# One output projection block and one x2 chain for batch 0, and high query parts on ScalarE

**Trace summary.** How to read it: one execution, slowest core, us unless ns; L and a number is a source line. 1 busy time by engine, 2 the same in 40 slices (tenths; PEclk the granted TensorE clock), 3 DMA queues, 4 the chain that set the end, 5 groups by cost and what they waited for, 6 DMA issues and landing times. The chain is left out here.

```text
span 109.7 us, 2260 instructions
## 1 busy us (share of the span) xinstructions
PE 102.5 (93%) x843; PEld 70.9 (65%) x843; DVE 88.8 (81%) x219; ACT 74.2 (68%) x112; POOL 26.2 (24%) x42
## 2 busy tenths in 40 slices
PE   6999999998999999999999999999999999999930
PEld 6846567756755654766544453453879998999820
DVE  0737995898888999999899999997978995637482
ACT  3233999949688988898888998999723422434620
POOL 4004943857208100640000035210302030200000
PEclk9999999999999999999999999999999999999998
DMA  3999999999931970079000000000095000020002
GB/s 88 274 277 345 282 412 409 311 307 231 226 56 34 205 152 0 0 149 185 6 0 0 6 0 0 0 0 6 3 179 108 6 0 0 0 96 0 6 0 96
DMA packets 8058, 12.22 MB, mean 111 GB/s; under 512 B 880, under 2 KB 5360, under 8 KB 8048
## 3 DMA queue, kind: packets, MB, share of 16 engines
q1 hardware_dynamic: 6336, 8.13, 23.1%
q0 software_dynamic: 1280, 3.80, 18.3%
q10 hardware_dynamic: 432, 0.15, 0.5%
HBM read 7.75 MB, written 0.52 MB: 75 GB/s over the span
## 5 line engine op out<-in xcount | busy, mean ns | idle before, releaser
L533 ACT ACTIVATE weights<-ps,mask_bias 128x1024 f32<-128x1024 f32 x32 | 33.7, 1112 | 5.4 <-PE ps L1184 5.4
L869 DVE TENSOR_SCALAR weights<-weights 128x1024 f32<-128x1024 f32 x32 | 21.5, 684 | 2.1 <-ACT weights L533 2.0
L1210 PE MATMUL ps<-weights,v_sb 128*17 128x256 f32 x256 | 17.5, 382 | 0.6 <-DVE weights L869 0.5
L1210 PEld LDWEIGHTS ps<-weights,v_sb 128*17 128x17 f32 x256 | 5.6, 96 | 10.2 <-issue 5.2
L335 POOL TENSOR_TENSOR rstd<-var_eps,power 128x2 f32<-128x2 f32 x6 | 5.0, 829 | 22.6 <-DVE var_eps L612 22.6
L1184 PE MATMUL ps<-q_high,k_high 32*128 32x512 f32 x64 | 9.0, 493 | 0.3 <-issue 0.3
L494 ACT ACTIVATE hidden_high<-silu 128x512 fp32r<-128x512 f32 x6 | 3.8, 632 | 8.1 <-DVE silu L941 5.7
L574 ACT ACTIVATE silu<-ps,col 128x256 f32<-128x256 f32 (+1 forms) x12 | 5.0, 466 | 6.0 <-PE ps L1048 6.0
L391 POOL TENSOR_TENSOR rstd<-var_eps,power 128x1 f32<-128x1 f32 x4 | 3.6, 894 | 19.7 <-DVE var_eps L817 15.3
L1088 PE MATMUL ps<-w_in_sb,z_t 128*128 128x512 f32 x16 | 7.9, 616 | 0.0
L1184 PEld LDWEIGHTS ps<-q_high,k_high 32*128 32x128 f32 x64 | 3.7, 181 | 6.1 <-issue 5.6
(11 more groups left out here) (175 smaller groups left out, 261.6 us busy)
## 6 DMA issues: line engine op xcount, KB each, us to landing
ctx_sb<-ctx_t SPq DMA_DIRECT2D x2, 512.0 KB, 7.1
w_in_sb<-w_in SPq DMA_DIRECT2D x3, 256.0 KB, 3.5
gate_sb<-gate_t SPq DMA_DIRECT2D x1, 768.0 KB, 10.0
down_sb<-down_t SPq DMA_DIRECT2D x1, 768.0 KB, 17.8
gate_low<-gate_sb POOLq DMA_DIRECT2D x1, 768.0 KB, 7.3
down_low<-down_sb POOLq DMA_DIRECT2D x1, 768.0 KB, 5.8
row<-rows SPq DMA_DIRECT2D x1, 640.0 KB, 8.9
up_sb<-up_t SPq DMA_DIRECT2D x1, 640.0 KB, 12.4
```

The costliest lines, as they stand in the source:

```text
L533: nc.scalar.activation(weights[:, (e - 1) % NE], ps[:, k0:k0 + 2, :].rearrange("p a (h s) -> p (a h) s", h=2), ACT.Exp, scale=SCORE_SCALE, ...
L869: nc.vector.tensor_scalar(w, w, E_HIGH, E_LOW, ALU.min, ALU.max).then_inc(clipped, 1)
L1210: last = nc.tensor.matmul(ps[32 * j:32 * j + HD + 1, bank("pv", b, c), S * half:S * (half + 1)], v_sb[:, b * KT + kt, (2 * c + half) * HG ...
```

**Old kernel.**

| what | before |
|---|---|
| median of 3 runs | 111.68 us (111.35 to 111.99) |
| the profiled execution | 111.64 us, its span 109.7 us |
| TensorE (PE) busy | 102.5 us, 93% |
| VectorE (DVE) busy | 88.8 us, 81% |
| ScalarE (ACT) busy | 74.2 us, 68% |
| GpSimd (POOL) busy | 26.2 us, 24% |
| granted TensorE clock, mean | 0.997 |
| exponentials L533 | x32, 1112 ns each, idle before them 5.4 us |
| clips L869 | x32, 684 ns each |

**Task.**

```python
x1 = ln(2 * x + Y @ W_out + b_out)              # Y = gate * Q, from ln(x)
q = heads(x1 @ Wq.T + bq)                       # 2 x 16 x 256 x 16
k = heads(ctx @ Wk.T + bk); v = heads(ctx @ Wv.T + bv)
scores = clip(where(attend, q @ k.T / 4, -1e4), -50, 50)
ctx_out = softmax(scores) @ v                   # back to 2 x 256 x 256
delta = clip(residual_scale, 0, 0.3) * (ctx_out @ Wo.T + bo)
delta = ln(delta) * ln_gamma + ln_beta
x2 = ln(x1 + delta)
h = silu(x2 @ gate_w.T * gate_s) * (x2 @ up_w.T * up_s)
out = ln(x2 + (h @ down_w.T) * down_s)
```

**Change tried.**

- Batch 0's output projection is made for both tiles at once in unit 9, in one bank fill, with one bias product of 512 columns. Batch 1's bias product takes 128 rows, all but two of them zeros in `bo_parts`, in place of two rows.
- The cross normalisation and the `x2` chain on VectorE take both tiles together, at steps 4, 5, 7, 8, 10 and 11 of batch 1.
- The transposes of `x2` of batch 0 come ahead of the weighting in unit 14 in place of behind it.
- For `q(0, 0)` and `q(1, 1)`, ScalarE writes the two high parts straight from PSUM; `bq_half` holds the bias for them.
- ScalarE's four moves of down weights are placed elsewhere: behind steps 7 and 13 of batch 0, and around the first SiLU. The DMA that adds the whole down weights goes in two halves, each with its own semaphore.
- One half of the projection `q(0, 1)` goes ahead of the first scores.

```diff
...
@@ -73,7 +74,7 @@
         return {0: [(("k", 1, 0), 4)], 1: [(("a", 1), 7), (("k", 1, 1), 5)],
                 2: [(("y", 1), 7)], 3: [(("v", 1, 0), 4)], 4: [(("v", 1, 1), 5), (("x1t", 1), 6)],
                 5: [(("q", 1, 0), 4), (("v", 1, 2), 6)], 6: [(("q", 1, 1), 5)]}.get(w, [])
-    return {6: [(("x2t", 0), 2)]}.get(w, [])
+    return []
 
 
 def score_banks(b, s):
@@ -104,13 +105,15 @@
         b, s = divmod(n, STEPS)
         return [(("pv", b, s // (2 * KT)), [6 + s // (2 * KT)])] if s % (2 * KT) == 0 else []
 
-    jobs += scores_of(0)
-    jobs += [(("v", 0, 2), [4]), (("q", 0, 1), [5])]
+    jobs += [(("q", 0, 1), [5])] + scores_of(0)
+    jobs += [(("v", 0, 2), [4])]
     for u in range(B * UNITS):
         if u + 1 < B * UNITS:
             jobs += scores_of(u + 1)
-        if u - UNITS - 1 in range(TT):
-            jobs += [(("delta", 0, u - UNITS - 1), [7])]
+        if u == UNITS + 1:
+            jobs += [(("delta", 0), [7])]
+        if u == X2T_UNIT:
+            jobs += [(("x2t", 0), [2])]
         for n in weighed_in(u):
             jobs += pv_of(n)
         jobs += [(job, [k]) for job, k in side_jobs(*divmod(u, UNITS))]
@@ -161,13 +164,14 @@
         k_hl = [sb(f"k_{n}", [P, DC, B * T], F32R) for n in HIGH_LOW]
         q_hl = [sb(f"q_{n}", [P, 2, DC, S], F32R) for n in HIGH_LOW]
         q_sb = sb("q_sb", [P, DC, S])
+        bq_half = sb("bq_half", [P, 2, DC])
         w_gated = sb("w_gated", [P, DC, D])
-        one_rows = sb("one_rows", [2, P], F32R)
+        one_rows = sb("one_rows", [P, P], F32R)
         ones_col = sb("ones_col", [P, 1])
         eps_col = sb("eps_col", [P, 1])
         last_std = sb("last_std", [P, TT])
         first_std = sb("first_std", [P, TT])
-        bo_high, bo_parts = (sb(name, [2, D], F32R) for name in ("bo_high", "bo_parts"))
+        bo_high, bo_parts = sb("bo_high", [2, D], F32R), sb("bo_parts", [P, D], F32R)
         v_sb = sb("v_sb", [P, B * KT, NH, HD + 1])
         weights = sb("weights", [P, NE, HG, S])
         total_inv = sb("total_inv", [P, 2 * S // 32])
...
@@ -326,6 +331,7 @@
                                     pattern=[[-1, P]], channel_multiplier=1).then_inc(ident_ready, 1)
             nc.gpsimd.memset(v_sb[:, :, :, HD:], 1.0 + PROB_EPS).then_inc(v_ones, 1)
             nc.gpsimd.memset(one_rows[:].bitcast(F32), 1.0)
+            nc.gpsimd.memset(bo_parts[:].bitcast(F32), 0.0)
             nc.gpsimd.memset(ones_col[:], 1.0).then_inc(ones_ready, 1)
             pool.wait_ge(const_ready, 1)
             uses = [0]
@@ -351,6 +357,11 @@
                                              power[:].rearrange("p (a c) -> p a c", a=TT), ALU.pow))
                 nc.gpsimd.tensor_tensor(pair_inv[:, b], norm_inv[:, b, :, 0], norm_inv[:, b, :, 1],
                                         ALU.mult).then_inc(pair_ready[b], 1)
+            def low_down(n):
+                run = slice(DOWN_RUN * n, DOWN_RUN * (n + 1))
+                pool.wait_ge(down_negated, n + 1)
+                nc.gpsimd.dma_start(down_hl[1][:, run], down_sb[:, run],
+                                    accum_op=ALU.add).then_inc(down_low_ready[n], 16)
             def low(hl, raw, ready):
                 nc.gpsimd.dma_start(hl[1][:], raw, accum_op=ALU.add).then_inc(ready, 16)
             def scale_gain():
@@ -385,16 +396,10 @@
             pool.wait_ge(up_high_ready, DC)
             low(up_hl, up_sb[:], up_low_ready)
             x1_shifted(1)
-            def inverse_root_of(b, t):
-                uses[0] += 1
-                pool.wait_ge(var_ready, uses[0])
-                nc.gpsimd.tensor_tensor(rstd[:, b, t:t + 1], var_eps[:, b, t:t + 1], power[:, 0:1],
-                                        ALU.pow).then_inc(rstd_ready, 1)
-            for t in range(TT):
-                for _ in ("cross", "second"):
-                    inverse_root_of(0, t)
-            pool.wait_ge(down_negated, FC // DOWN_RUN)
-            low(down_hl, down_sb[:], down_low_ready)
+            low_down(0)
+            inverse_root(0)
+            inverse_root(0)
+            low_down(1)
             inverse_root(1)
             inverse_root(1)
             inverse_root(0)
@@ -414,6 +419,16 @@
                 nc.scalar.activation(q_sb[:, c, :], ps[:, bank("q", b, c), 0:S], ACT.Identity,
                                      bias=col[:, C_BQ + c:C_BQ + c + 1]).then_inc(*take("q", b, c))
 
+            def take_q_high(b, c):
+                act.wait_ge(*filled("q", b, c))
+                act.wait_ge(bias_halves, 1)
+                if b > 0:
+                    act.wait_ge(*filled("scores", b - 1, 2 * KT * (c + 1) - 1))
+                for half in range(2):
+                    ins = nc.scalar.activation(q_hl[0][:, half, c, :], ps[:, bank("q", b, c), 0:S], ACT.Identity,
+                                               scale=col[:, C_HALF + half:C_HALF + half + 1],
+                                               bias=bq_half[:, half, c:c + 1])
+                ins.then_inc(q_high_ready[b][c], 1)
             def take_aq(b):
                 act.wait_ge(*filled("aq", b))
                 for c in range(DC):
@@ -517,6 +532,7 @@
             take_x1_t(0)
             square_norms(1, 0)
             gate_high(1)
+            take_q_high(0, 0)
             take_q(0, 0)
             square_norms(1, 1)
             gate_negative(1)
@@ -544,6 +560,7 @@
                     if b == 0 and s == 7:
                         take_k(1, 1)
                         up_high(1)
+                        down_weights(0)
                     if b == 0 and s == 9:
                         up_negative(1)
                         output_bias()
@@ -551,18 +568,15 @@
                         take_x1_t(1)
                     if b == 0 and s == 13:
                         take_q(1, 0)
-                        down_weights(0)
+                        down_negative(0)
                     if b == 0 and s == 15:
+                        take_q_high(1, 1)
                         take_q(1, 1)
-                    if b == 1 and s == 5:
-                        down_negative(0)
-                    if b == 1 and s == 7:
-                        down_weights(1)
                     if b == 1 and s == STEPS - 1:
                         x2_high(0)
 
             nc.scalar.preload_act_table(ACT.Silu)
-            down_negative(1)
+            down_weights(1)
             def silus(b, m):
                 n = b * (FC // 2) + m
                 act.wait_ge(*filled("gate", b, m))
@@ -577,7 +591,10 @@
                     last.then_inc(*take("gate", b, m))
                 else:
                     last.then_inc(tail_silu, 1)
-            for m in range(FC // 2):
+            silus(0, 0)
+            down_negative(1)
+            hidden_high(0, 0)
+            for m in range(1, FC // 2):
                 silus(0, m)
                 hidden_high(0, m)
             x2_high(1)
...
@@ -650,6 +667,10 @@
                 dve.wait_ge(loaded["col"], 16)
                 nc.vector.tensor_scalar(res2[:, 0:1], col[:, C_RS:C_RS + 1], 0.0, 0.3,
                                         ALU.max, ALU.min).then_inc(res_ready, 1)
+                for half in range(2):
+                    last = nc.vector.tensor_scalar(bq_half[:, half, :], col[:, C_BQ:C_BQ + DC],
+                                                   col[:, C_HALF + half:C_HALF + half + 1], None, ALU.mult)
+                last.then_inc(bias_halves, 1)
                 dve.wait_ge(res_ready, 1)
                 nc.vector.tensor_tensor(res2[:, 1:2], res2[:, 0:1], res2[:, 0:1], ALU.mult).then_inc(res_ready, 1)
             def first_residual(b):
@@ -729,9 +750,10 @@
                 for half in range(2):
                     ins = nc.vector.tensor_scalar(q_hl[0][:, half, c, :], q_sb[:, c, :],
                                                   col[:, C_HALF + half:C_HALF + half + 1], None, ALU.mult)
-                ins.then_inc(q_high_ready, 1)
+                ins.then_inc(q_high_ready[b][c], 1)
             def split_q_low(b, c):
-                dve.wait_ge(q_high_ready, DC * b + c + 1)
+                dve.wait_ge(q_high_ready[b][c], 1)
+                dve.wait_ge(*taken("q", b, c))
                 for half in range(2):
                     ins = nc.vector.scalar_tensor_tensor(out=q_hl[1][:, half, c, :], in0=q_sb[:, c, :],
                                                          scalar=col[:, C_HALF + half:C_HALF + half + 1],
@@ -746,9 +768,10 @@
                 last.then_inc(down_scaled, 1)
             def split_bo():
                 dve.wait_ge(bo_high_ready, 1)
+                dve.wait_ge(ones_ready, 1)
                 link(nc.vector.tensor_scalar(row[0:2, R_BO:R_BO + D], row[0:2, R_BO:R_BO + D],
                                              col[0:2, C_PART:C_PART + 1], None, ALU.mult))
-                nc.vector.scalar_tensor_tensor(out=bo_parts[:], in0=bo_high[:], scalar=col[0:2, C_PART + 1:C_PART + 2],
```

(91 more changed lines are left out.)

**Estimate beforehand.** TensorE was taken to bound batch 1's attention and the feed-forward part; -0.15 us at the start, +0.1 in batch 0, -0.1 to +0.1 in batch 1 and freed VectorE gave about -0.2: 111.5 us, range 110.7 to 112.2.

**Effect.** The kernel now needs 0.94% less time.

The changed kernel takes 110.82 us, the kernel before 111.72 us (medians of 8 runs each); the ratio is 0.9906, with a 95% interval of 0.988 to 0.9933. By the ratio that is faster by about 1.0 us, 0.75 to 1.3; the medians lie 0.90 us apart. One of the eight runs of the changed kernel fell in the slower state of the chip, at 113.55 us, and the ratio leaves it out.

What follows compares the result with a forecast made beforehand.

Steps and rivals of the forecast that it cites:

- no change the likeliest: Whole kernel: a time within 0.5% of the kernel before, chance 0.46; faster by over 0.5% had 0.32, slower 0.22.
- The feed-forward part stays bound by TensorE and unchanged: Feed-forward part behind the attention: TensorE sets its time, and the change leaves it as it was.
- One projection block for both tiles: Batch 1's attention: eight projection products, 1.99 us, and a bias product, about 0.4, hold TensorE roughly 2.45 us.
- the 1.7 us that ScalarE is relieved of: Batch 1's exponentials: without two moves of down weights, 0.86 and 0.84 us, ScalarE alone could start its run of eight sooner.
- the forecast for batch 1: Sum's term for batch 1: -0.1 to +0.1 us, ScalarE's relief turning into a wait for TensorE.
- The saving of about 0.1 us: Joined projection block on TensorE: one bias product for both tiles saves only about 0.1 us.
- 0.15 us expected at the start: Start: VectorE's 0.97 us of high parts moves to ScalarE; low parts and first exponential come perhaps 0.15 us sooner.
- The sum's named terms: Whole kernel: -0.15 us at the start, +0.1 in batch 0, -0.1 to +0.1 in batch 1.
- the rest of its -0.2: Freed VectorE, which loses 0.6 us of work in batch 0: counted in to reach about -0.2 us in all.
- ScalarE's 0.9 us more in batch 0: Behind step 15 of batch 0: two high query parts, about 0.9 us, land mostly in waits for scores.
- `x2` of batch 0 ready just when TensorE asks for it: The x2 chain for both tiles starts later but has fewer small operations; x2 put at 73.5 us, just in time.
- the slower ending near 112.4 us: Case where the 2.45 us block starves ScalarE longer than its relief and x2 reaches TensorE about half a microsecond late.

**Why the prediction was wrong in its size.**

The prediction was 111.5 us, 0.2 faster, with no change the likeliest; the kernel took 110.82 us against 111.72, by the ratio 1.0 us less (0.9906, 0.988 to 0.9933). The time lay inside the range of 110.7 to 112.2. The main cause of the measured gain is one that the prediction held to be none: the feed-forward part behind the attention, where batch 1's output projection runs too, is 0.7 us shorter. Two things make it so. Batch 1's bias product on 128 rows in place of 2 gives 0.36 us, and a new 16-byte tile that moves all later tiles by 32 bytes gives 0.3 us. Batch 1's attention, with one joined projection block and without the moves of down weights, gives the other 0.26 us. The three make 0.92 of the 0.96 us that the trace is shorter from the first exponential on.

- **"The feed-forward part stays bound by TensorE and unchanged": this step failed.** Bound by TensorE it was, and so what TensorE itself took less came out at the end in full. The change of batch 1's bias product from 2 to 128 rows was put at nothing, and no reason was given. Before, the 2-row product stood between 128-row products, and the stretch from the last up product over bias and projection to the next gate product took 2.28 us; with 128 rows it took 1.90, and with only the 2 rows put back 2.27, with the kernel at 111.24 us. The 2-row load started together with its product, 0.21 us behind the product ahead, where the 128-row load started 0.12 us ahead of its own. From the start of the 2-row product to that of the first projection product it took 0.42 us, with 128 rows 0.23. By the Trainium skill, TensorEngine Tiling (Array Packing), Key Properties, a change of tiling mode drains TensorE. The longer gap on either side of the 2-row product fits that, but no run here shows that this product is such a change. Batch 0's bias product, which follows the 32-row scores, was left on 2 rows and was not tried on 128.
- **What the diff's allocations do was no step at all.** The new tile `bq_half` takes 16 bytes per partition. With this tile alone added to the kernel before, unused, the feed-forward products came 0.117 us apart in place of 0.120 and the part was 0.30 us shorter; with the tile laid elsewhere in the changed kernel they came 0.120 apart and it was 0.29 longer. The gate and up weights, allocated ahead of it, do not move, the `x2` parts do. Which of the moved tiles matters, and why, was not tried.
- **One projection block for both tiles, 2.45 us on TensorE, was to eat the 1.7 us that ScalarE is relieved of: right in its way, too large in size.** The relief did turn into a wait for TensorE, of 1.86 us in one piece. But the block took 2.25 us, not 2.45: the bias product held TensorE 0.32 us in place of about 0.4, and the eight products 1.93 us to the next one's start. From the first exponential to ScalarE's read of batch 0's `x2` it takes 46.74 us, before 47.00: 0.26 less, where the forecast for batch 1 was 0.1 less to 0.1 more. From the start of the first bias product to the second scores behind it TensorE now needs 5.12 us (60.23 to 65.35), before 5.58 (60.59 to 66.17). The saving of about 0.1 us that the joined block was given was too small already by the prediction's own terms, which make it 2 x 1.39 - 2.45 = 0.33 us; the trace has 2.25 us for 1.39 and 1.37. What of the 0.26 us belongs to the joined `x2` chain and the earlier transposes was not tried apart.
- **The relief and the block need each other, which the prediction did not say.** The new places of the moves of down weights, put alone into the kernel before, took 111.88 us, ratio 1.001: TensorE, with one projection in each of two units, let the exponentials start just where they had. The changed kernel with these moves put back took 47.28 us in the attention against 47.00 before. With both it took 46.74.
- **High query parts on ScalarE and the earlier half projection: 0.15 us expected at the start, none found.** From the read of the transposed `x1` to the first exponential it took 5.14 us against 5.06 before, and without these moves 5.06 again. The sum's named terms come to -0.05 us; the rest of its -0.2 was laid to the VectorE time that the query parts free, from no row, and it did not show either. ScalarE's 0.9 us more in batch 0 did go into waits for scores, as predicted: the attention is as long with them as without (46.74 and 46.73 us). The 0.37 us by which the profiled execution's first exponential came sooner was there, and larger (0.45 us), ahead of these moves.
- **`x2` of batch 0 ready just when TensorE asks for it: right.** TensorE's transposes of `x2` ran at 72.74 us, as soon as both tiles were normalised, with no wait of the engine shown, against 73.5 us predicted; the slower ending near 112.4 us needed it late.

**What to carry to other kernels.**

Where one engine is busy from end to end, read its own sequence at each odd shape: a cheap product on 2 rows between products on 128 rows cost 0.36 us more than the same product padded with zeros. Relief of one engine pays only when the engine it waits for has room at that very place: the same moves brought nothing alone and 0.54 us beside the joined block. And a diff that adds even 16 bytes of SBUF moves the operands behind it; before a gain as small as 0.3% is put down to the instructions, time the old kernel with the new allocation.

**What the runs showed of the hardware.**

- Products of 128x256 fp32r and their loads take 279 and 188 ns, or 282 and 191 ns (up to 1 ns more or less), by where the tiles lie, with the same instructions and the clock granted at full speed. All tiles allocated behind a 16-byte tile moved by 32 bytes, the `x2` parts among them, the gate and up weights not; every one of the eight traces is at the level that its layout says.
- A 2-row weight load between 128-row products is not put under the product ahead of it: it started 0.21 us behind that product's start, with its own product, while the load of 128 rows started with the product ahead and 0.12 us before its own. The load itself lasts the same, 0.18 and 0.19 us. The Trainium skill, TensorE: Matmul & The Clock Gate, Step-by-step: what each phase is for, says that loads are pulled ahead of running products where row groups don't conflict or the background buffer is the target. The 128-row load here agrees; the 2-row load shows no pulling ahead.
